# Local attention of a four-layer transformer program: q, k and v from split float32r products, the shifted input brought by DMA

## The chip, the cores and the metric

The kernel runs on one core of a Trainium2 chip. The metric is the device time of one execution in microseconds, median of several runs. Engines: TensorE (PE), VectorE (DVE), ScalarE (ACT), GpSimd (POOL) and SyncE (SP), which here only issues DMAs.

## The reference, cut to what matters

Four layers follow one another on x of 16 sequences of 256 tokens and 128 features: a linear attention, a local transformer of depth 2, a causal attention of 16 heads, and a mixture of 8 experts. The change is in the local transformer. One of its layers is:

```
def _layer(x, wqkv, qs, ksc, wo, lg, lb, w1, b1, w2, b2):
    h = shift_token(x)            # features 64..127 come from the token before, token 0 gets zero
    qkv = h @ wqkv                # 128 -> 3 x 512
    q, k, v = ...                 # 8 heads of 64
    q = l2norm(q) * qs; k = l2norm(k) * ksc
    q, k = rotary_xpos(q, k)
    o = local_attention(q, k, v)  # window 64, softmax
    x = x + o @ wo
    h = shift_token(x); h = layernorm(h) * lg + lb
    h = h @ w1 + b1; a, g = split(h); h = a * gelu(g)
    return x + h @ w2 + b2
```

## The kernel before

The program holds x in SBUF, features on partitions, in M.xb[:, 0] and M.xb[:, 1] (layer 0 of the local transformer reads the first, layer 1 the second; each sequence's result goes to the second). Its stages follow each other: `linear_attention` (to 207 us), `local_transformer` (207 to 1193 us, two layers, each an attention over 16 sequences and a feed-forward part over 8 blocks of 512 tokens), `causal_attention`, `experts`. Every engine has its own program; all order between engines is by semaphores with counts.

In the linear attention POOL only adds a bias to x_tok, once per sequence (line 167), when a DMA has brought it. wqkv of both layers is loaded at the very start into M.b_wqkv, c_w (the causal weights) into M.c_w.

In the local attention a sequence is worked in four slots c = 0 to 3, one for each pair of heads. `over_local` writes out the order: sequences 0 and 15 apart, the 14 between in a loop over two. Each engine's `slot` interleaves the work of three sequences: the attention of sequence s, the projection of s+1 and s+2. What matters here:
- POOL, line 493, `shift`: two copies of 64 partitions, M.xb to h_fea[u], the second one token later; done in slot 3 for sequence s+2 and in the prologue for sequences 0 and 1. Then `rotate_k` (lines 508 to 513: three multiplications, an addition) in slot 3 (tile 1) and in slot 1 (tile 0), and `normalise` (line 519) in every slot, which in slot 1 comes ahead of rotate_k and in slot 3 behind it.
- PE, line 562, `project`: h_fea as weights, 512 columns of wqkv for q and 512 for k, in slot 1 (tile 1 of s+1) and in slot 3 (tile 0 of s+2). Line 571, `values`: 512 columns for v, in slots 0 and 1. A sequence has six such products of 512 columns, a layer 96. PE's order in slot 3 is: score, turn_q, weigh, turn_k, project, turn. In slot 0: score, values, weigh, turn. In slot 1: score, turn_q, weigh, values, project, turn, turn_k. In slot 2: score, project_o, weigh, turn.
- DVE: invert (line 878), mask (four operations, line 871), in slot 0 then rotate_q and sum_squares (855, 857, 845, 847), take_turned (884), scale_k (852); in slot 2 scale_k and rotate_q behind the mask.
- ACT: takes q, k, v and the turned weights out of PSUM, exponents, squares, roots.
- SP, line 473: table_scale; then per layer wo, w1, w2 and cols, the last three when the layer before has written its output.

The bank R (R_BANK) is shared by v, the turned q and k, and the output projection; r_filled and r_read count its uses in order. The tables must be made (tables_ready) before POOL starts on layer 0. At the end of the stage POOL splits c_w into M.c_w_hi and M.c_w_lo (lines 549 to 553) for the causal layer, after its own last rotation (line 548). The feed-forward part of a layer starts with centring (PE, lines 684 and 685), squares and roots (ACT, 809 to 816) and normalisation (DVE, lines 938 and 939); PE's centring of block b needs the normalised block b - 4.

A split product exists elsewhere in the program: `in_three` in the causal layer and lines 1481 to 1483 in the experts, on float32r operands, one MATMUL each where a float32 product takes two.

Of the kernel before, what the change touches and what calls it, by code (L numbers as in the profile page):

```python
# [5 lines left out]
F32 = mybir.dt.float32  # L6
# [7 lines left out]
P = 128  # L14
# [83 lines left out]
def linear_attention(nc, M, dram):  # L98
# [4 lines left out]
    with ctx:  # L103
# [31 lines left out]
        biased, spare = sem("a_biased"), sem("a_spare")  # L135
# [23 lines left out]
        def _(pool):  # L159
            pool.sem_inc(biased, C)  # L160
            pool.wait_ge(M.ready_a, M.READY_A)
            gate(pool, spare)
            with pool.Fori(0, SEQ // 2) as i:
                for u in range(2):
                    pool.wait_ge(x_tok_loaded[u], i * 16 + 16)
                    gate(pool, spare)
                    nc.gpsimd.tensor_tensor(x_tok[u][:, :, :], x_tok[u][:, :, :], M.a_bo[:, :].unsqueeze(1).broadcast_to([P, TILES, DIM]), ALU.add).then_inc(biased, 1)

# [212 lines left out]
def local_transformer(nc, M, dram):  # L381

    ctx = ExitStack()
    with ctx:
# [8 lines left out]
        h_fea = [sb(f"b_h{u}", [P, TOK]) for u in range(2)]  # L393
        sq = sb("b_sq", [P, 2 * INNER])
# [23 lines left out]
        h_ready, qk_made = sem("b_h_ready"), sem("b_qk_made")  # L418
# [55 lines left out]
        def _(sp):  # L474
            sp.dma_start(table_scale[:, :, :, :], dram["b_table_scale"].partition_broadcast(P)).then_inc(table_loaded, 16)
            with sp.Fori(0, LAYERS) as l:
# [5 lines left out]
                sp.dma_start(cols[:, :], dram["b_cols"][bass.ds(l, 1), :, :].rearrange("l p n -> p (l n)")).then_inc(ffn_loaded, 16)  # L482

        @block.gpsimd
        def _(pool):
            for s in (h_ready, k_rotated, weights_ready):
                pool.sem_inc(s, C)
# [5 lines left out]
            def shift(l, s, u, v_place):  # L493
                if v_place is not None:
                    pool.wait_ge(r_filled, C + v_place + 1)
                pool.wait_ge(k_rotated, C + tile(l, s, 0) - 2)
                gate(pool, spare)
                nc.gpsimd.tensor_copy(h_fea[u][0:64, :], M.xb[0:64, l, bass.ts(s, TOK)]).then_inc(h_ready, 1)
                pool.wait_ge(h_ready, C + 2 * (l * SEQ + s) + 1)
                gate(pool, spare)  # L500
                nc.gpsimd.tensor_copy(h_fea[u][64:P, 1:TOK], M.xb[64:P, l, bass.ds(s * TOK, TOK - 1)]).then_inc(h_ready, 1)  # L501
                pool.wait_ge(h_ready, C + 2 * (l * SEQ + s) + 2)
                gate(pool, spare)
# [17 lines left out]
            def prologue(l):  # L521
                shift(l, 0, 0, None)
                shift(l, 1, 1, None)
# [3 lines left out]
            def slot(l, s, u, c, past, ahead):  # L527
                if c == 3 and ahead:
                    shift(l, s + 2, u, r_place(l, s, "v1"))
# [18 lines left out]
            pool.wait_ge(k_rotated, C + LAYERS * SEQ * TILES)  # L548
# [7 lines left out]
        def _(pe):  # L556
# [4 lines left out]

            def project(l, s, u, j):
# [1375 lines left out]
```

## Time and profile before

| | us |
|---|---|
| median of 3 runs (2272.86 to 2281.81) | 2280.11 |
| profiled execution | 2271.63 |
| its span, first to last instruction | 2269.8 |
| PE busy (85% of the span) | 1939.2 |
| DVE busy | 1290.2 |
| ACT busy | 1120.1 |
| POOL busy | 771.6 |

The profile shows one execution. "Busy" is the time in which an engine had an instruction running. The ends of matmuls are modelled, so for PE the starts are the better measure. The granted clock of TensorE is given as a share of full speed: 1.00 is 2.4 GHz and 0.50 is 1.2 GHz. In a timeline row the number in brackets is how long the engine stood idle before it, and behind the arrow is what ended that wait.

### The profile page before, as it was taken

Reading aid. Unit: us, or ns where it says so; the run is one execution under the profiler, and the core shown is the slowest. Engines: PE = TensorE matmul, PEld = TensorE weight load, DVE = VectorE, ACT = ScalarE, POOL = GpSimd, SP = SyncE. Lnnn points to the kernel's source line nnn. Section 1 sums busy time; section 2 is a strip of 40 time slices with the busy share of each in tenths; the row PEclk is TensorE's granted clock in tenths of the full one; section 3 lists DMA queues with packets and bytes.
Section 4 is the critical chain, followed back from the end, with each engine's and each line's share of the span. In section 5 each row is a group of like instructions: output and inputs, shape, how many; then the busy total and the mean of one; then the engine's idle time right before and its main releaser. Section 6 shows DMA issues by size and latency. Waiting matters only on the chain. (4 is left out here: it accounts for less than half of the span.)

```text
span 2269.8 us, 43502 instructions
## 1 busy us (share of the span) xinstructions
PE 1939.2 (85%) x12450; PEld 1394.3 (61%) x12450; DVE 1290.2 (57%) x4628; ACT 1120.1 (49%) x3511; POOL 771.6 (34%) x985
## 2 busy tenths in 40 slices
PE   3765788888897788888897998989998899999997
PEld 2543455555433555555435766667766689898897
DVE  4775566666433666666335666666666555444434
ACT  3443566666532666666525565656565544111111
POOL 0001456566301665656303344434344300000240
PEclk8776899999997999999999999999999999999999
DMA  3001000000000000000002000000000000000000
GB/s 110 28 18 33 1 0 0 0 0 0 5 0 10 0 0 0 0 0 0 0 0 77 1 0 0 0 0 0 0 0 0 1 1 1 1 6 5 5 5 19
DMA packets 15407, 18.61 MB, mean 8 GB/s; under 512 B 1776, under 2 KB 13680, under 8 KB 14832
## 3 DMA queue, kind: packets, MB, share of 16 engines
q1 hardware_dynamic: 15344, 17.86, 2.4%
q8 instruction: 28, 0.46, 0.1%
q14 instruction: 35, 0.29, 0.0%
HBM read 15.76 MB, written 2.10 MB: 8 GB/s over the span
## 5 line engine op out<-in xcount | busy, mean ns | idle before, releaser
L1032 POOL TENSOR_TENSOR c_prob<-c_prob,c_inv_sum 128x256 f32<-128x256 f32 (+1 forms) x256 | 206.1, 826 | 361.2 <-DVE c_inv_sum L1317 361.2
L1225 ACT ACTIVATE c_prob<-c_prob,c_neg 128x128 f32<-128x128 f32 (+1 forms) x512 | 226.7, 445 | 127.3 <-DVE c_neg L1326 127.3
L519 POOL TENSOR_TENSOR b_prob<-b_prob,b_inv_sum 128x256 f32<-128x256 f32 (+1 forms) x256 | 178.9, 720 | 269.3 <-DVE b_inv_sum L878 269.3
L746 ACT ACTIVATE b_prob<-b_prob,b_neg 128x128 f32<-128x128 f32 (+1 forms) x512 | 212.1, 417 | 16.9 <-DVE b_neg L871 16.9
L1326 DVE CUSTOM_DVE_ANT_0 c_prob<-banks,mask_c 128x128 f32<-128x128 f32 (+1 forms) x512 | 152.1, 353 | 93.4 <-PE banks L1093 93.4
L871 DVE CUSTOM_DVE_ANT_0 b_prob<-banks,d_w,b_root 128x128 f32<-128x128 f32 (+1 forms) x512 | 165.5, 379 | 44.8 <-PE banks L606 41.2
L1550 PEld LDWEIGHTS banks<-d_w,d_hid 128*128 128x128 f32 x1536 | 179.0, 193 | 3.4
L1550 PE MATMUL banks<-d_w,d_hid 128*128 128x128 f32 x1536 | 179.1, 276 | 0.0
L1597 ACT ACTIVATE d_hid<-banks 128x512 f32<-128x512 f32 x96 | 57.2, 598 | 231.0 <-PE banks L1483 230.5
L884 DVE COPY b_prob_t<-banks 128x384 f32<-128x384 f32 x128 | 71.3, 557 | 166.1 <-PE banks L615 166.1
L628 PE MATMUL banks<-b_prob_t,b_v 128*64 128x256 f32 (+1 forms) x1024 | 113.5, 342 | 36.5 <-ACT b_o_fea L756 36.4
L568 PE MATMUL banks<-b_wqkv,b_h 128*128 x256 | 129.0, 629 | 11.0 <-POOL b_h L501 11.0
L1093 PE MATMUL banks<-c_qk 64*128 64x128 f32 (+1 forms) x1024 | 118.8, 350 | 12.6 <-DVE c_qk L1311 12.0
L628 PEld LDWEIGHTS banks<-b_prob_t,b_v 128*64 128x64 f32 x1024 | 65.9, 138 | 100.1 <-issue 42.5
L1311 DVE COPY c_qk<-banks 128x512 f32<-128x512 f32 x128 | 88.4, 690 | 67.4 <-PE banks L1077 67.4
L615 PEld LDWEIGHTS banks<-ident,b_prob 128*128 128x128 f32 x768 | 87.4, 142 | 51.3 <-issue 47.3
L615 PE MATMUL banks<-ident,b_prob 128*128 128x128 f32 x768 | 109.9, 280 | 7.6 <-POOL b_prob L519 7.6
L1481 PE MATMUL banks<-d_x_lo,d_w_hi 128*128 128x512 f32 x256 | 107.1, 418 | 9.5 <-DVE d_hid L1712 3.7
L1102 PE MATMUL banks<-ident,c_prob 128*128 128x128 f32 x768 | 108.1, 278 | 2.8 <-POOL c_prob L1032 2.8
L1740 POOL CAST d_x_hi<-xb 128x512 fp32r (+1 forms) x8 | 5.1, 634 | 308.5 <-PE banks L1483 308.0
L606 PE MATMUL banks<-b_k_fea,b_q_fea 64*128 64x128 f32 (+1 forms) x1024 | 105.2, 324 | 1.2 <-DVE b_neg L871 1.2
L1483 PE MATMUL banks<-d_x_hi,d_w_lo 128*128 128x512 f32 x256 | 101.5, 397 | 0.0
(253 smaller groups left out, 4648.4 us busy)
## 6 DMA issues: line engine op xcount, KB each, us to landing
d_w<-in_d_w SPq DMA_DIRECT2D x2, 2048.0 KB, 10.7
x_fea<-in_x_fea SPq DMA_DIRECT2D x16, 128.0 KB, 2.2
x_tok<-in_x SPq DMA_DIRECT2D x16, 128.0 KB, 2.2
b_wqkv<-in_b_wqkv SPq DMA_DIRECT2D x1, 1536.0 KB, 7.8
d_w<-in_c_w SPq DMA_DIRECT2D x1, 1536.0 KB, 11.0
out_x<-b_wo SPq DMA_DIRECT2D x4, 256.0 KB, 2.2
out_x<-a_wkv SPq DMA_DIRECT2D x4, 256.0 KB, 2.3
b_w<-in_b_w SPq DMA_DIRECT2D x2, 341.0 KB, 3.4
```

What stands on the lines that cost most here:

```text
L519: nc.gpsimd.tensor_tensor(w, w, inv_sum[c % 2][:, :, j:j + 1].broadcast_to([P, 2, b - a]), ALU.mult).then_inc(weights_ready, 1)
L568: last = mm(bank(Q_BANK + part), h_fea[u][:, j * P:(j + 1) * P], M.b_wqkv[:, l, part * INNER:(part + 1) * INNER], start=True, stop=True)
L615: last = nc.tensor.transpose(bank(b)[:, t * P:(t + 1) * P], prob[c % 2][:, h, t * P:(t + 1) * P], M.ident[:, :])
L628: last = mm(bank(PV)[h * LO_D:(h + 1) * LO_D, at], v_tok[u][:, j, g * LO_D:(g + 1) * LO_D], prob_t[c % 2][:, h, weights], start=(j == 0), ...
L746: a(w, w, ACT.Exp, bias=neg[c % 2][:, k:k + 1], scale=-1.0, accum_out=row_sum[c % 2][:, h, j:j + 1]).then_inc(exped, 1)
L871: v.tensor_tensor_reduce(prob[c % 2][:, h, lo:hi], bank(SCORES + h)[:, a:b], M.mask_b[:, a:b], root[u][:, j, 2 * c + h:2 * c + h + 1], 3e3 ...
L1032: nc.gpsimd.tensor_tensor(w, w, inv_sum[c % 2][:, :, j:j + 1].broadcast_to([P, 2, b - a]), ALU.mult).then_inc(S["weights_ready"], 1)
L1093: last = mm(bank(SCORES + h)[:, at], qk[c % 2][rows, 0, queries], qk[c % 2][rows, 1, 0:keys], start=True, stop=True)
L1102: last = nc.tensor.transpose(bank(b)[:, t * P:(t + 1) * P], prob[c % 2][:, h, t * P:(t + 1) * P], M.ident[:, :])
L1225: a(w, w, ACT.Exp, bias=neg[c % 2][:, k:k + 1], scale=-1.0, accum_out=row_sum[c % 2][:, h, j:j + 1]).then_inc(S["exped"], 1)
L1326: v.tensor_tensor_reduce(prob[c % 2][:, h, lo:hi], bank(SCORES + h)[:, lo:hi], M.mask_c[:, lo:hi], -1.0, 3e38, ALU.add, ALU.min, neg[c % 2 ...
L1550: last = mm(bank(4 + e % 2)[:, t * P:(t + 1) * P], hid[e % 2][:, k, t * P:(t + 1) * P], M.d_w2[:, e, k, :], start=(k == 0), stop=(k == KF ...
```

## The change

- q, k and v are each made by three products on float32r parts instead of one float32 product: hi x lo, hi x hi, lo x hi, in the same bank (`in_three`, used by `project` and `values`).
- wqkv is split once, by POOL during the linear attention: a cast and a subtraction of 192 columns per sequence. The parts M.b_w_hi and M.b_w_lo lie in the memory of M.c_w_hi and M.c_w_lo.
- The shift is no longer made by POOL's two copies; SP issues two DMAs from M.xb to h_fea per sequence (64 partitions each), when sequence n-2 has been split and all earlier loads have landed. In layer 0 all of SP's loads but the first now stand behind the wait for the tables.
- POOL's `split_h` takes the place of `shift`: a cast of h to float32r (128 x 256) and a subtraction (128 x 256).
- The split of c_w waits for r_filled of the whole stage, as the memory is in use until then.

```diff
@@ linear_attention, POOL
+            W_CUT = LAYERS * 3 * LO_H * LO_D // SEQ
+            pool.wait_ge(M.loaded_b, M.LOADED_B)
+
+            def split_w(i, n):
+                cut = lambda w: w[:, :, :].rearrange("p l c -> p (l c)")[:, bass.ts(n, W_CUT)]
+                nc.gpsimd.tensor_copy(cut(M.b_w_hi), cut(M.b_wqkv)).then_inc(w_high, 1)
+                pool.wait_ge(w_high, n + 1)
+                gate(pool, spare)
+                nc.gpsimd.tensor_tensor(cut(M.b_w_lo), cut(M.b_wqkv), cut(M.b_w_hi).bitcast(F32), ALU.subtract)
...
                     nc.gpsimd.tensor_tensor(x_tok[u][:, :, :], x_tok[u][:, :, :], M.a_bo[:, :].unsqueeze(1).broadcast_to([P, TILES, DIM]), ALU.add).then_inc(biased, 1)
+                    split_w(i, 2 * i + u)
@@ local_transformer
+        h_hi, h_lo = ([sb(f"b_h_{part}{u}", [P, TOK], F32R) for u in range(2)] for part in ("hi", "lo"))
@@ SP
             sp.dma_start(table_scale[:, :, :, :], dram["b_table_scale"].partition_broadcast(P)).then_inc(table_loaded, 16)
+            sp.wait_ge(tables_ready, 3 + LAYERS)
             with sp.Fori(0, LAYERS) as l:
...
                 sp.dma_start(cols[:, :], dram["b_cols"][bass.ds(l, 1), :, :].rearrange("l p n -> p (l n)")).then_inc(ffn_loaded, 16)
+                with sp.Fori(0, SEQ // 2) as i:
+                    for u in range(2):
+                        n = l * SEQ + 2 * i + u
+                        sp.wait_ge(h_split, C + n - 1)
+                        gate(sp, spare)
+                        sp.wait_ge(h_loaded, 32 * n)
+                        gate(sp, spare)
+                        sp.dma_start(h_fea[u][0:64, :], M.xb[0:64, l, bass.ts(2 * i + u, TOK)]).then_inc(h_loaded, 16)
+                        sp.dma_start(h_fea[u][64:P, 1:TOK], M.xb[64:P, l, bass.ds((2 * i + u) * TOK, TOK - 1)]).then_inc(h_loaded, 16)
@@ POOL
-            def shift(l, s, u, v_place):
+            def split_h(l, s, u, v_place):
                 if v_place is not None:
                     pool.wait_ge(r_filled, C + v_place + 1)
-                pool.wait_ge(k_rotated, C + tile(l, s, 0) - 2)
+                pool.wait_ge(h_loaded, 32 * (l * SEQ + s) + 32)
                 gate(pool, spare)
-                nc.gpsimd.tensor_copy(h_fea[u][0:64, :], M.xb[0:64, l, bass.ts(s, TOK)]).then_inc(h_ready, 1)
-                pool.wait_ge(h_ready, C + 2 * (l * SEQ + s) + 1)
+                nc.gpsimd.tensor_copy(h_hi[u][:, :], h_fea[u][:, :]).then_inc(h_high, 1)
+                pool.wait_ge(h_high, C + l * SEQ + s + 1)
                 gate(pool, spare)
-                nc.gpsimd.tensor_copy(h_fea[u][64:P, 1:TOK], M.xb[64:P, l, bass.ds(s * TOK, TOK - 1)]).then_inc(h_ready, 1)
-                pool.wait_ge(h_ready, C + 2 * (l * SEQ + s) + 2)
-                gate(pool, spare)
+                nc.gpsimd.tensor_tensor(h_lo[u][:, :], h_fea[u][:, :], h_hi[u][:, :].bitcast(F32), ALU.subtract).then_inc(h_split, 1)
...
-            pool.wait_ge(k_rotated, C + LAYERS * SEQ * TILES)
+            pool.wait_ge(r_filled, C + LAYERS * R_USES)
@@ PE
+            def in_three(out, h, w):
+                mm(out, h[0], w[1], start=True, stop=False)
+                mm(out, h[0], w[0], start=False, stop=False)
+                return mm(out, h[1], w[0], start=False, stop=True)
...
                 if j == 0:
-                    pe.wait_ge(h_ready, C + 2 * (l * SEQ + s) + 2)
+                    pe.wait_ge(h_split, C + l * SEQ + s + 1)
...
-                    last = mm(bank(Q_BANK + part), h_fea[u][:, j * P:(j + 1) * P], M.b_wqkv[:, l, part * INNER:(part + 1) * INNER], start=True, stop=True)
+                    last = in_three(bank(Q_BANK + part), [h[u][:, j * P:(j + 1) * P] for h in (h_hi, h_lo)],
+                                    [w[:, l, part * INNER:(part + 1) * INNER] for w in (M.b_w_hi, M.b_w_lo)])
...
-                mm(bank(R_BANK), h_fea[u][:, j * P:(j + 1) * P], M.b_wqkv[:, l, 2 * INNER:3 * INNER], start=True, stop=True).then_inc(r_filled, 1)
+                in_three(bank(R_BANK), [h[u][:, j * P:(j + 1) * P] for h in (h_hi, h_lo)],
+                         [w[:, l, 2 * INNER:3 * INNER] for w in (M.b_w_hi, M.b_w_lo)]).then_inc(r_filled, 1)
@@ program
+        M.b_w_hi, M.b_w_lo = (w[:, :, :].rearrange("p w c -> p (w c)").rearrange("p (l c) -> p l c", l=LAYERS) for w in (M.c_w_hi, M.c_w_lo))
```

## Rows read from the trace of the kernel before

**Rows 1.** Busy time by engine, granted clock (PEclk), DMA share, GB/s: one steady sequence.

```profile
400.00:422.80 22.80, 20.03 (x135) 12.78 (x132) 15.32 (x56) 15.13 (x52) 14.08 (x19) 1.00 0.00 0
```

**Rows 2.** Timeline of PE in that sequence: start us, duration us, engine, line, operation.

```profile
400.83 1.88 PE L568 MATMUL banks<-b_wqkv,b_h 128*128 x4
402.55 0.82 PE L615 MATMUL banks<-ident,b_prob 128*128 128x128 f32 x6
...
409.74 0.87 PE L628 MATMUL banks<-b_prob_t,b_v 128*64 128x256 f32 x8 [1.19 <-ACT b_o_fea L756]
...
415.26 0.65 PE L588 MATMUL banks<-ident,b_rot 128*128 128x128 f32 x4 [1.22 <-POOL b_rot L513]
...
423.62 1.88 PE L568 MATMUL banks<-b_wqkv,b_h 128*128 x4
```

**Rows 3.** Timeline of DVE and POOL in the same sequence.

```profile
404.41 0.35 DVE L871 CUSTOM_DVE_ANT_0 b_prob<-banks,d_w,b_root 128x128 f32<-128x128 f32 x1 [0.28 <-PE banks L606]
...
413.87 1.26 POOL L513 TENSOR_TENSOR b_rot<-b_rot 128x512 f32<-128x512 f32 x1
...
418.25 0.40 POOL L501 COPY b_h<-xb 64x255 f32 x1 [0.25 <-POOL b_h L498]
...
419.00 1.28 POOL L508 TENSOR_TENSOR b_rot<-b_k_unit,b_tables 128x512 f32<-128x512 f32 x1 [0.35 <-DVE b_k_unit L852]
```

**Rows 4.** Timeline of PE in the experts: two split products of 512 columns.

```profile
1903.81 0.40 PE L1482 MATMUL banks<-d_x_hi,d_w_hi 128*128 128x512 f32 x1
...
1904.04 0.40 PE L1483 MATMUL banks<-d_x_hi,d_w_lo 128*128 128x512 f32 x1
```

**Rows 5.** Groups by line, POOL: busy us, mean ns; idle us before them.

```profile
L1041 POOL TENSOR_TENSOR d_w_lo<-d_w,d_w_hi (+1 forms) x16 | 11.6, 726 | 4.0 <-POOL d_w_hi L1038 4.0
L167 POOL TENSOR_TENSOR x_tok<-x_tok,a_bo 128x256 f32<-128x256 f32 x16 | 11.4, 725 | 184.8 <-DMA x_tok<-in_x 184.7
...
L1038 POOL CAST d_w_hi<-d_w (+1 forms) x16 | 6.4, 398 | 0.0
```

**Rows 6.** Timeline at the start of the two layers: PE's first projection, SP's DMA issues.

```profile
215.11 3.78 PE L568 MATMUL banks<-b_wqkv,b_h 128*128 x4 [8.33 <-POOL b_h L501]
...
705.14 0.33 SPq L480 DMA_DIRECT2D b_w<-in_b_w  x1
...
706.26 0.33 SPq L482 DMA_DIRECT2D b_cols<-in_b_cols  x1
...
706.77 2.66 PE L568 MATMUL banks<-b_wqkv,b_h 128*128 x4 [2.71 <-POOL b_h L501]
```

**Rows 7.** DMA issues of the page: KB each, median us from issue to landing.

```profile
x_fea<-in_x_fea SPq DMA_DIRECT2D x16, 128.0 KB, 2.2
...
b_w<-in_b_w SPq DMA_DIRECT2D x2, 341.0 KB, 3.4
```

**Rows 8.** Timeline after layer 1's attention: POOL's split of c_w, start of the feed-forward part.

```profile
1093.92 2.77 POOL L549 TENSOR_SCALAR d_w<-d_w 128x1024 f32<-128x1024 f32 x1
...
1099.22 1.99 PE L596 MATMUL banks<-b_o_fea,b_wo 128*128 128x256 f32 x8 [0.66 <-ACT b_o_fea L756]
1099.59 6.67 POOL L553 TENSOR_TENSOR c_w_lo<-d_w,c_w_hi 128x3072 fp32r<-128x3072 f32 x1
...
1109.38 0.49 DVE L939 TENSOR_SCALAR b_rot<-b_rot,b_cols  x1
...
1113.16 1.02 PE L684 MATMUL banks<-xb,center 128*128 x2
```

**Rows 9.** Timeline in layer 0's first sequences: a DVE operation beside one of POOL.

```profile
254.16 1.26 POOL L513 TENSOR_TENSOR b_rot<-b_rot 128x512 f32<-128x512 f32 x1
254.90 0.56 DVE L847 TENSOR_SCALAR b_ss<-b_ss 128x16 f32<-128x16 f32 x1
```

**Rows 10.** The instructions of line 847: duration in ns, shortest/median/longest.

```profile
L847 DVE TENSOR_SCALAR b_ss<-b_ss x64: 174/175/561, 221.3 to 1066.8; 128x16 f32<-128x16 f32 x64
```

**Rows 11.** Busy time by engine, as rows 1: a stretch of the causal layer.

```profile
1260.00:1272.00 12.00, 9.56 (x67) 6.81 (x63) 8.37 (x38) 6.96 (x26) 3.31 (x5) 0.86 0.00 1
```

More of the change, by code:

```diff
@@ L134, in linear_attention @@
         x1_stored = sem("a_x1_stored")
-        biased, spare = sem("a_biased"), sem("a_spare")
+        biased, spare, w_high = sem("a_biased"), sem("a_spare"), sem("a_w_high")
         own_v = [sem(f"a_vector_steps{k}") for k in range(4)]
@@ L417, in local_transformer @@
         tables_ready, table_loaded = sem("b_tables_ready"), sem("b_table_loaded")
-        h_ready, qk_made = sem("b_h_ready"), sem("b_qk_made")
+        h_loaded, h_high, h_split, qk_made = sem("b_h_loaded"), sem("b_h_high"), sem("b_h_split"), sem("b_qk_made")
         squared, summed, rooted = sem("b_squared"), sem("b_summed"), sem("b_rooted")
@@ L482, in _ @@
                 sp.dma_start(cols[:, :], dram["b_cols"][bass.ds(l, 1), :, :].rearrange("l p n -> p (l n)")).then_inc(ffn_loaded, 16)
+                with sp.Fori(0, SEQ // 2) as i:
[7 more added lines that the diff above has]
+                        sp.dma_start(h_fea[u][64:P, 1:TOK], M.xb[64:P, l, bass.ds((2 * i + u) * TOK, TOK - 1)]).then_inc(h_loaded, 16)
         @block.gpsimd
         def _(pool):
-            for s in (h_ready, k_rotated, weights_ready):
+            for s in (h_high, h_split, k_rotated, weights_ready):
                 pool.sem_inc(s, C)
@@ L521, in prologue @@
             def prologue(l):
-                shift(l, 0, 0, None)
-                shift(l, 1, 1, None)
+                split_h(l, 0, 0, None)
+                split_h(l, 1, 1, None)
                 for j in range(TILES):
@@ L528, in slot @@
                 if c == 3 and ahead:
-                    shift(l, s + 2, u, r_place(l, s, "v1"))
+                    split_h(l, s + 2, u, r_place(l, s, "v1"))
                 if c == 3 and ahead is not None:
```

## The prediction

> **What bounds the kernel now.** I read the page first, for the shares. TensorE (PE) is the busiest engine, but the change touches only the two attention stages of the local transformer, so I cut one steady sequence (two tiles, 22.8 us) out of layer 0. There [rows 1] PE is busy for 20.03 of 22.80 us at full clock, VectorE 15.32, ScalarE 15.13, GpSimd (POOL) 14.08. That looks like a PE bound, and shorter products would then pay in full. The order of events says something narrower. In [rows 2] the reader is to see that PE stands still twice per sequence: 1.19 us before the weighing at 409.74 (for ScalarE's copy of the outputs), and 1.22 us before the turn of k at 415.26 (for POOL's rotation). In [rows 3] the second wait is traced: VectorE starts the masks at 404.41, as soon as PE has scored, and runs without a break into the q rotation, the sum of squares and the scaling of k; POOL then normalises and rotates, its last addition ending at 413.87 + 1.26 = 415.13, and PE goes on at 415.26. The loop that sets the period is therefore: the projection of slot 3, the turn of weights, the scores, VectorE's run of slot 0, POOL's rotation, the turn of k, the scores of slot 2, VectorE, the turn of q, ScalarE's copy, the turn of k, and the next slot-3 projection at 423.62. Of the six products of a sequence only the two of slot 3 lie on that loop. The four others (two for v, two of slot 1) stand in front of a wait that some other engine ends.
>
> **The change, part by part.**
> 1. Products. A float32 product of 512 columns takes two MATMULs; a projection (two products) takes 402.55 - 400.83 = 1.72 us from its first start to the next work [rows 2]. Split products of 512 columns start 0.23 us apart [rows 4], so six take 1.38 us, and about 0.03 more for the first: 1.41, a gain of 0.31 us. On the loop stand 14 slot-3 projections per layer (the last two sequences have none): 28 x 0.31 = 8.7 us off. Bounds: with 0.1 us extra at a first start 6.7; if the first is free, 28 x 0.34 = 9.5. The other four products of a sequence gain some 0.7 us that goes into the two waits; I cost it at nothing. What is late next is what is late now, VectorE and POOL.
> 2. POOL in slot 3. The two shift copies take 0.40 each with a gap of 0.25 between (1.05 us; the second stands in [rows 3]). They become a cast and a subtraction of 128 x 256: 0.40 and 0.73 by the same forms elsewhere [rows 5], with the same gap 1.38 us, 0.33 more. The cover: at present POOL is free at 418.65 and the rotation waits until 419.00, for VectorE. Moreover slot 1 has three of the shorter products (0.5 us), so VectorE's reciprocal and with it POOL's normalisation before the split come earlier by more than the loop does. Cost 0. Were that cover gone it would be 28 x 0.33 = 9.2 us.
> 3. The shift by DMA in the steady part. SyncE is asked for sequence s+2 as soon as s has been split, a whole period of 22.8 us ahead; a DMA of 128 KB on this queue lands 2.2 us after issue [rows 7]. Nothing waits. Cost 0; if it did show, POOL's split would wait, and behind it the rotation and then PE.
> 4. The shift at each layer's start. Here nothing is ahead. In layer 1 the queue issues w1 at 705.14, and cols at 706.26, so 0.56 us apart [rows 6]; the two halves of h follow to about 707.4 and land at 709.6; waking, cast, gap and subtraction take 1.6 us more; PE starts at 711.3 in place of 706.77, 4.6 us later. In layer 0 SyncE now waits for the tables, where POOL waits, and puts wo, w1, w2 and cols ahead of h. PE starts there at 215.11 [rows 6], some 1.5 us after that release (two copies and their gaps); five steps of 0.56, a start and a landing make 5.1, the split 1.6: 6.7 less 1.5, 5.2 us later. Together +9.8. Bounds: h queues behind the layer's weights, and those landed after 3.4 us in place of 2.2 [rows 7]: up to 2 x 1.2 = 2.4 more. Below: POOL's copies were no part of the loop elsewhere, so no gain.
> 5. The products of a layer's start. At 215.11 a projection takes 3.78 us against 1.88 in the steady part: PE is at the lower of its two clock levels. A projection there gains about 0.68. Three are exposed per layer. The first of layer 1 ran partly fast (2.66 us) because the feed-forward stage had just ended [rows 6]; it will come later, after the drop, and gains nothing; the third ends as the clock returns and gains half. Together I take 2.4 off; bounds 0 and 4.1 (six at 0.68).
> 6. Splitting wqkv in the first stage. 16 casts and 16 subtractions of 192 columns, by three quarters of [rows 5] 0.30 and 0.55 us, on an engine that idles 184.8 us there waiting for DMAs. The work of a pair starts with its bias and lasts 2 x (0.73 + 0.30 + 0.25 + 0.55) = 3.7 us, which is over before VectorE comes to that pair's operations from SBUF to SBUF. Cost 0; bound above 16 x 0.3 = 5 if VectorE meets it. The new wait for wqkv precedes a bias that is needed much later.
> 7. The split of c_w moves. It waited for POOL's own rotations and now waits for the last bank of layer 1, that is for the output projection at 1099.22, ending near 1101.3 [rows 8]. Now it begins at 1093.92 and its subtraction at 1099.59, 5.7 us behind; from 1101.3 on, the subtraction runs from 1107.0 to 1113.7 in place of ending at 1106.3. The needed result is far off. But VectorE's scalar operation of line 939 at 1109.38 would fall into the subtraction. That such an operation waits out a POOL operation is seen in [rows 9]: line 847 beside POOL's addition takes 0.56 us and ends with it at 255.4, where its median is 0.175 [rows 10]. So the first hn is ready at 1114.2; PE's centring of block 4, now at 1113.16, needs it: 1.0 us later, and the stage after it keeps that. +1.0; bounds 0 and 4.3.
>    The Trainium skill (SBUF — State Buffer, Who interferes with whom) says that VectorE and GpSimd share one pair of ports as an exclusive lock, whoever starts first keeping it for the whole instruction. By that rule parts 2 and 6 could also lose, against any VectorE operation in its two-port mode or with two SBUF inputs; the masks read one input from PSUM, so by it too part 2 stays at 0.
>
> **Sum.** -8.7 + 0 + 9.8 - 2.4 + 0 + 1.0 = -0.3 us. The profiled execution took 2271.63 us (span 2269.8) and would take 2271.3. It is 8.5 us under the median of the three runs, 2280.11, which themselves spread over 9; on the median's footing the forecast is 2279.8 us. No change is what can't be told from 0.5% (11.4 us) here.
>
> **The rivals.**
> A. PE is the bound after all: the two waits shrink with PE's own work, and all 192 products pay. Each gains 0.86 - 0.69 = 0.17 us: 32.6 off in place of 8.7, sum -24, 2256 us. For it: 88% busy. Against it: both waits recur in every sequence and end on VectorE, ScalarE and POOL. Chance 0.12.
> B. PE's clock. The waits grow from 1.2 to about 1.7 us, and PE's busy share falls from 88 to about 85%. In the causal stage a stretch of 12 us with PE busy 80% had a granted clock of 0.86 [rows 11]: 0.28 x 12 = 3.4 us at the lower level, in which 1.7 us of work are lost. One such fall in every second sequence costs 14 x 1.7 = 24 us: 2304. It decides where the share of the local stage comes down to the one of that stretch. Against it: 85 is nearer to 88, where the clock was 1.00. [...] Chance 0.08.
> C. POOL's cover in slot 3 is gone (part 2), because the split meets VectorE's operations or lasts longer than its forms elsewhere: +9.2, with the landing times at their bound +11.3 in all: 2291. Chance 0.10; half of that over the line of 0.5%.
> D. The DMA does not delay a layer's start, since something else there ends later: -10 us, 2270. Against it: PE's start is released by POOL's copy in both layers. Chance 0.05.
>
> **Numbers.** The forecast has 0.65. Faster by over 0.5% takes A, half of D and 0.02 of the forecast's lower end: 0.17. Slower takes B, half of C and 0.03 of its upper end: 0.16. Within 0.5%: 0.67. The range, 2264 to 2292 us, adds the bounds of parts 1, 4, 5 and 7 on either side, and takes in C and D, not A or B.
>
> **What would show it.** Right, if a steady sequence lasts 22.5 us in place of 22.8, with PE's waits before the weighing and the turn of k grown to 1.4 and 1.7 us; if PE's first product comes 5 us later in both layers, released by POOL's subtraction, which was released by a DMA; if line 939's first operation in layer 1 is long, ending with POOL's 6.7 us subtraction. Wrong, if a period is 21.8 us (A), if the granted clock of the local stage is under 1.00 (B), if POOL's rotation no longer waits for k_unit in slot 3 (C), or if the split waits for h_loaded inside the loop.

## The result, and the profile after

The changed kernel takes 2298.57 us (median of 4 runs, 2295.47 to 2301.64), the kernel before in the same comparison 2277.85 us (median of 4, 2272.86 to 2281.81). The ratio is 1.0092, 95% interval 1.0066 to 1.0118: slower by 0.9%. The forecast was 2279.8 us with a range to 2292; rival B, a clock that falls, had named 2304.

The profiled execution took 2301.64 us, against 2271.63 before. From the page of the changed kernel, the busy times and the DMA issues of the shift:

```profile
span 2299.8 us, 44215 instructions
PE 1946.8 (85%) x12642; PEld 1459.7 (63%) x12642; DVE 1294.1 (56%) x4628; ACT 1118.6 (49%) x3511; POOL 797.4 (35%) x1017
...
b_h<-xb SPq DMA_DIRECT2D x32, 64.0 KB, 2.0
b_h<-xb SPq DMA_DIRECT2D x32, 63.8 KB, 2.0
```

PE got cheaper products and is busy for longer (1939.2 before). That is the first sign that its instructions ran at another clock. To see where, I cut both spans at the same events and took differences (us):

| stretch | before | after | difference |
|---|---|---|---|
| linear attention | 206.8 | 205.2 | -1.6 |
| to the first projection, layer 0 | 8.3 | 12.7 | +4.4 |
| attention, layer 0 | 397.5 | 404.5 | +7.1 |
| feed-forward, layer 0 | 91.7 | 91.7 | 0 |
| to the first projection, layer 1 | 2.6 | 8.5 | +5.9 |
| attention, layer 1 | 394.6 | 404.6 | +10.0 |
| feed-forward, layer 1 | 91.7 | 94.2 | +2.5 |
| all behind it | 1076.8 | 1078.5 | +1.7 |

The attention stages, where the loop was to win 8.7 us, lose 17.1. A window row shows a stretch (columns as in [rows 1]: stretch, its length, then busy time and instructions of PE, of PE's weight loads (PEld), DVE, ACT and POOL, granted clock, DMA share, GB/s). First 338 us of steady sequences of layer 0, in the kernel before:

```profile
262.00:600.00 338.00, 296.30 (x1962) 189.42 (x1959) 221.34 (x800) 225.40 (x764) 204.36 (x261) 1.00 0.00 0
```

The changed kernel: the same stretch, one sequence of it without a fall (so I call a drop of the granted clock to its lower level), and two stretches around a fall:

```profile
262.00:600.00 338.00, 291.57 (x1988) 211.99 (x1986) 217.50 (x780) 216.12 (x729) 207.44 (x258) 0.95 0.02 5
...
405.80:428.30 22.50, 19.24 (x142) 14.05 (x140) 15.10 (x54) 15.12 (x52) 14.42 (x20) 1.00 0.02 6
...
322.90:328.00 5.10, 3.38 (x24) 2.61 (x24) 2.04 (x4) 3.04 (x9) 4.38 (x6) 0.99 0.00 0
328.00:331.50 3.50, 3.50 (x15) 2.59 (x12) 2.44 (x11) 2.41 (x11) 2.37 (x5) 0.52 0.00 0
```

The granted clock of the stage went from 1.00 to 0.95. It isn't a little lower everywhere: it is 1.00 in a whole sequence (405.80), and about the lower of its two levels, 1.2 of 2.4 GHz (0.52), in the 3.5 us from 328.00. What stands before such a fall is seen in the timeline of PE (start, duration, operation; in brackets its idle time before, and who ended it), first a sequence that has one:

```profile
324.51 0.82 PE L642 MATMUL banks<-ident,b_prob 128*128 128x128 f32 x6
327.05 0.65 PE L615 MATMUL banks<-ident,b_rot 128*128 128x128 f32 x4 [1.72 <-POOL b_rot L533]
327.63 1.20 PE L633 MATMUL banks<-b_k_fea,b_q_fea 64*128 64x128 f32 x8
328.76 3.25 PE L623 MATMUL banks<-b_o_fea,b_wo 128*128 128x256 f32 x8
...
405.83 0.47 PE L583 MATMUL banks<-c_w_lo,b_h_hi 128*128 x1
...
407.31 0.82 PE L642 MATMUL banks<-ident,b_prob 128*128 128x128 f32 x6
...
414.50 0.87 PE L655 MATMUL banks<-b_prob_t,b_v 128*64 128x256 f32 x8 [1.21 <-ACT b_o_fea L783]
...
420.03 0.65 PE L615 MATMUL banks<-ident,b_rot 128*128 128x128 f32 x4 [1.72 <-POOL b_rot L533]
420.61 0.82 PE L633 MATMUL banks<-b_k_fea,b_q_fea 64*128 64x128 f32 x8
421.37 1.99 PE L623 MATMUL banks<-b_o_fea,b_wo 128*128 128x256 f32 x8
...
428.30 0.48 PE L583 MATMUL banks<-c_w_lo,b_h_hi 128*128 x1
```

From 405.83 on it is a sequence that has none. The stop before the turn of k is 1.72 us in both (1.22 in [rows 2]). Behind it the scores take 1.20 in one and 0.82 in the other, the output projection 3.25 and 1.99. The sequence without a fall is as forecast: 428.30 - 405.83 = 22.47 us from projection to projection, in place of 22.8, and the projection itself 407.31 - 405.83 = 1.48 (forecast 1.41; 1.72 in [rows 2]). That is 0.24 us less; most of the rest of the 0.33 lies just ahead of it, where its first product starts 0.41 to 0.44 us behind the turn of k in place of 0.49.

I counted the sequences from POOL's first rotation product to that of the next, 14 steady ones per layer. Before, all 28 take 22.8 to 22.9 us. After, 8 take 22.5, 18 take 24.0 to 24.1 and two 23.5 to 23.6. The long ones come in rows of up to seven, with three short ones between such rows. The stop before the turn of k is 1.72 to 1.73 us in all 28, the short ones too.

### The profile page after: what moved, and what is told of

Read it like the earlier page. It is cut to its first block and busy times, and to the rows that moved or that the text cites. A ratio compares the mean times of both kernels' runs of the same rounds, so it can differ in the third digit from the quotient of the medians.

```text
span 2299.8 us, 44215 instructions
## 1 busy us (share of the span) xinstructions
PE 1946.8 (85%) x12642; PEld 1459.7 (63%) x12642; DVE 1294.1 (56%) x4628; ACT 1118.6 (49%) x3511; POOL 797.4 (35%) x1017
## 5 line engine op out<-in xcount | busy, mean ns | idle before, releaser
L633 PE MATMUL banks<-b_k_fea,b_q_fea 64*128 64x128 f32 (+1 forms) x1024 | 112.9, 342 | 1.5 <-DVE b_neg L898 1.1
L583 PE MATMUL banks<-c_w_lo,b_h_hi 128*128 x192 | 89.0, 464 | 23.7 <-POOL b_h_lo L523 21.4
L779 ACT ACTIVATE b_prob_t<-banks 128x384 f32<-128x384 f32 x128 | 62.6, 489 | 90.0 <-PE banks L642 89.9
```

Source lines behind the costliest of these rows:

```text
L633: last = mm(bank(SCORES + h)[:, a:b], q_fea[u][rows, c, queries], k_fea[u][rows, c, keys], start=True, stop=True)
```

## The experiments

Three explanations fit this so far. **The stop**: the clock falls because one stop of PE (a time in which it stands idle), the one before the turn of k, grew from 1.22 to 1.72 us. **The share**: it falls because PE works less in the stage as a whole (296.30 of 338 us above are 87.7%, 291.57 are 86.3%), wherever its stops lie; that is how rival B had put its deciding point. **The products**: it falls because of split products as such, a different kind of work for PE. A fourth question is the shift: what the DMA's late start costs and what it buys.

### Filling the long stop, with six products and with two

To the changed kernel, extra split products into bank R, whose result nobody reads, between the turn of the weights and the turn of k (the other kernel has range(6)):

```diff
+            def fill(u, place):
+                pe.wait_ge(r_read, C + place)
+                for _ in range(2):
+                    mm(bank(R_BANK), h_hi[u][:, 0:P], M.b_w_hi[:, 0, 0:INNER], start=True, stop=True)
...
                 if c == 1 and ahead:
+                    fill(1 - u, at("k0"))
                     turn_k(l, s + 1, 0, at("k0"))
```

> The changed kernel with six extra split products (512 columns, into bank R, overwritten afterwards) on PE in slot 1, after the turn of weights and before the wait for POOL's rotation; nothing is left out, work is added. Theory 1 (the clock falls because PE stands still too long and too often in a sequence, in slot 1 above all): the granted clock of the steady part goes back to 1.00, every period is 22.5 us or a little over, in place of 18 periods of 24.0; the time is about 27 us less than the changed kernel's, 2270 to 2276. Theory 2 (the float32r products themselves count too little for the clock, whatever the waits): the fill is of the same kind, so the clock stays at 0.93 and periods of 24.0 remain; the time is the same or higher, 2295 to 2310. Theory 3 (the loss is not the clock, but DMA or POOL in the loop): no change of the long periods.

> As the run before with two extra products in place of six (0.46 us, about what the split products of slot 1 had given up). Theory 1: if the length of the stop decides, the wait is back near 1.25 us as before the change, and the clock is 1.00 with periods of 22.5 us: 2270 to 2278. If PE's total work in a sequence decides, two may be too few: some periods of 24.0 remain, 2280 to 2295. Theory 2: no change, 2295 to 2305.

One run each: 2270.84 us with six, 2272.19 with two, beside 2273.43 for the kernel before. All steady sequences of both take 22.4 to 22.5 us. The windows of the one with six, then of the one with two:

```profile
262.00:600.00 338.00, 305.37 (x2147) 222.67 (x2148) 224.47 (x813) 226.30 (x769) 213.40 (x266) 1.00 0.02 5
```

```profile
262.00:600.00 338.00, 292.27 (x2091) 212.11 (x2090) 224.65 (x813) 226.92 (x770) 213.46 (x266) 1.00 0.02 5
```

The timeline of PE in the kernel with two:

```profile
413.38 0.71 PE L605 MATMUL banks<-c_w_hi,b_h_hi 128*128 128x512 f32 x2
415.29 0.65 PE L620 MATMUL banks<-ident,b_rot 128*128 128x128 f32 x4 [1.20 <-POOL b_rot L533]
```

Work that is of no use makes the kernel faster: with two products the attention stages take 390.2 and 388.4 us, 30 less in all than in the changed kernel (404.5 and 404.6). With two products the stop is 1.20 us, as in [rows 2] (1.22), and the clock is 1.00; with six it is under 0.3. PE is busy 292.27 us there, in the changed kernel 291.57: a busy share hardly tells the two apart, since the slow instructions count as busy too.

### The kernel before with a longer stop, without any split product

The kernel before, with the tile-1 products of q, k and v cut to 408 of 512 columns. The features from 408 on are left out of that tile.

```diff
-                    last = mm(bank(Q_BANK + part), h_fea[u][:, j * P:(j + 1) * P], M.b_wqkv[:, l, part * INNER:(part + 1) * INNER], start=True, stop=True)
+                    n = 408 if j == 1 else INNER
+                    last = mm(bank(Q_BANK + part)[:, 0:n], h_fea[u][:, j * P:(j + 1) * P], M.b_wqkv[:, l, part * INNER:part * INNER + n], start=True, stop=True)
```

(and the same in `values`)

> The kernel before the change, all float32, with the three products of tile 1 (q, k and v, slot 1) cut from 512 to 408 columns; the other columns are left out. PE's wait for POOL's rotation grows by 0.5 us to 1.74, as in the changed kernel, with no float32r product in the stage. Theory 1: long periods appear (22.8 + 1.5 = 24.3 us) and the granted clock of the stage falls to about 0.93 to 0.97; the time rises by 15 to 30 us over the kernel before, to 2290 to 2305. Theory 2: nothing changes, periods of 22.8, clock 1.00, 2272 to 2282.

One run: 2297.62 us, beside 2273.43. Windows and PE's timeline:

```profile
262.00:600.00 338.00, 291.78 (x1881) 191.55 (x1878) 214.62 (x767) 215.24 (x725) 199.92 (x255) 0.95 0.00 0
...
422.21 0.65 PE L590 MATMUL banks<-ident,b_rot 128*128 128x128 f32 x4 [1.73 <-POOL b_rot L513]
```

The kernel before falls just as the changed one does, 18 of 28 sequences at 24.3 to 24.4 us, once its stop is 1.73. Its products are all float32, and nothing of the split or the DMA is in it. The change's product form is not the cause; that it made the work in front of the stop shorter is.

### The changed kernel with the four other products in float32

```diff
                 for part in range(2):
+                    if j == 1:
+                        last = mm(bank(Q_BANK + part), h_hi[u][:, j * P:(j + 1) * P].bitcast(F32), M.b_w_hi[:, l, part * INNER:(part + 1) * INNER].bitcast(F32), start=True, stop=True)
+                        continue
...
-                in_three(bank(R_BANK), [h[u][:, j * P:(j + 1) * P] for h in (h_hi, h_lo)],
-                         [w[:, l, 2 * INNER:3 * INNER] for w in (M.b_w_hi, M.b_w_lo)]).then_inc(r_filled, 1)
+                mm(bank(R_BANK), h_hi[u][:, j * P:(j + 1) * P].bitcast(F32), M.b_w_hi[:, l, 2 * INNER:3 * INNER].bitcast(F32), start=True, stop=True).then_inc(r_filled, 1)
```

Those four leave the low parts out; the two of slot 3, which lie on the loop, stay split.

> The changed kernel with the four products of a sequence that are not on the loop (v, and q and k of tile 1) made as one float32 product each on the high parts; their low parts are left out. DMA and POOL's work stay as in the changed kernel. Theory 1 and 2 both: clock 1.00, periods of 22.5 us (the slot-3 products still split), time 27 us less than the changed kernel's, 2270 to 2276. Theory 3: the long periods remain, since DMA and POOL are untouched: 2295 to 2302.

One run: 2276.45 us, beside 2273.43, just above the 2270 to 2276 expected. The windows:

```profile
262.00:600.00 338.00, 295.23 (x2015) 196.99 (x2013) 225.31 (x817) 228.62 (x775) 211.89 (x265) 1.00 0.02 5
```

No sequence falls in full (the first of layer 1 takes 23.5, all others 22.5). So the shorter products off the loop gave nothing, as forecast, and took the clock away; the two on the loop give the whole gain. The 3.0 us over the kernel before in this pair are less than such single runs of this kernel can tell from nothing.

### The two extra products in the other stop

The stop and the share are still mixed up in the fills. This kernel has the same two extra products as above, but in slot 1 behind the turn of q, that is in the stop before the weighing (bank of q):

```diff
+            def fill(l, s, u):
+                pe.wait_ge(q_rotated, C + tile(l, s, 1))
+                for _ in range(2):
+                    mm(bank(Q_BANK), h_hi[u][:, 0:P], M.b_w_hi[:, 0, 0:INNER], start=True, stop=True)
...
                     turn_q(l, s + 1, 0, at("q0"))
+                    fill(l, s + 1, 1 - u)
```

> The changed kernel with the same two extra products as in the run that ended the falls, but in PE's other stop, ahead of the weighing of slot 1 (into bank Q, overwritten afterwards). PE's work in a sequence is the same as there; the stop before the weighing shrinks to about 0.9 us, the one before the turn of k stays at 1.7. If a single stop's length decides, periods of 24.0 us remain, as many as in the changed kernel (18 of 28), and the time is 2293 to 2303. If PE's work in a sequence decides, wherever it is put, all periods are 22.5 and the time is 2270 to 2276.

One run: 2302.5 us, beside 2272.35 (median of 11). Windows and timeline:

```profile
262.00:600.00 338.00, 296.31 (x2005) 214.59 (x2005) 217.42 (x774) 216.27 (x731) 207.29 (x258) 0.95 0.02 5
...
418.58 0.87 PE L660 MATMUL banks<-b_prob_t,b_v 128*64 128x256 f32 x8 [0.75 <-ACT b_o_fea L789]
...
424.13 0.65 PE L620 MATMUL banks<-ident,b_rot 128*128 128x128 f32 x4 [1.74 <-POOL b_rot L533]
424.71 1.27 PE L638 MATMUL banks<-b_k_fea,b_q_fea 64*128 64x128 f32 x8
425.91 3.17 PE L628 MATMUL banks<-b_o_fea,b_wo 128*128 128x256 f32 x8
```

The same work, added 5 us ahead of the long stop, shortens the other stop to 0.75 and changes nothing: 18 of 28 sequences are long again. In total PE has here the work of the kernel with two fills in the long stop, and the clock of the changed kernel. That rules the share out.

One thing stays mixed up. Each kernel that shortened the long stop did it by work put directly ahead of it, and each that lengthened it took work away there. Whether it is the length of the stop that counts, or how much PE does in the few microseconds around it, isn't separated by these runs.

### How long a stop is too long

One fill in place of two; and the kernel before cut to 460 columns in place of 408 (columns 460 and up of that tile left out).

```diff
-                for _ in range(2):
+                for _ in range(1):
```

```diff
-                    n = 408 if j == 1 else INNER
+                    n = 460 if j == 1 else INNER
```

> The changed kernel with one extra product in the stop before the turn of k, in place of two or six: PE's stop there is about 1.5 us, between the 1.2 at which no sequence had a fall and the 1.7 at which 18 of 28 had one. If falls come by degrees with the length of the stop, about half as many periods of 24.0 us, 2280 to 2290. If there is an edge between, either none (2270 to 2276) or as many as in the changed kernel (2293 to 2303).

> The kernel before the change, all float32, with the three products of tile 1 cut to 460 columns; the other columns are left out. The stop before the turn of k is about 1.5 us here too. It is to show the same number of long periods (24.3 here) as the split kernel with one extra product, if only the stop's length matters: none and 2272 to 2276, some and 2278 to 2290, or as many as with 408 columns and 2293 to 2300.

One run each: 2269.97 us and 2274.19, beside 2275.56. Windows and PE's timeline in the first, then in the second:

```profile
262.00:600.00 338.00, 289.55 (x2080) 210.93 (x2080) 224.20 (x812) 226.13 (x769) 212.84 (x266) 1.00 0.02 5
...
414.87 0.66 PE L620 MATMUL banks<-ident,b_rot 128*128 128x128 f32 x4 [1.42 <-POOL b_rot L533]
```

```profile
262.00:600.00 338.00, 293.32 (x1953) 189.75 (x1953) 221.22 (x798) 223.51 (x762) 203.76 (x261) 0.99 0.00 0
...
416.02 0.65 PE L590 MATMUL banks<-ident,b_rot 128*128 128x128 f32 x4 [1.49 <-POOL b_rot L513]
```

Of all kernels here the first has the least busy PE, 289.55 us, at a clock of 1.00. Put together by the length of this stop, in kernels of both forms of product (a sequence counts when it is long in full; those that are long in part come below):

| stop, us | kernel | sequences that fall, of 28 |
|---|---|---|
| under 0.3 | six fills | 0 |
| 1.15 to 1.23 | before; two fills; float32 off the loop | 0 |
| 1.37 to 1.44 | one fill | 0 |
| 1.47 to 1.49 | before, 460 columns | 1 |
| 1.70 to 1.76 | after; fills elsewhere; before, 408 columns; copies by POOL (below) | 18, 18, 18, 19 |

The same number had been expected of one fill and of 460 columns; it is 0 and 1. Between 1.49 and 1.70 us nothing was measured, so whether this is an edge or a steep slope isn't shown.

The length of a stop by itself doesn't decide, either. The first k turned in a layer's first steady sequence waits longer than any of these, in most kernels. Here it is in layer 0, first in the kernel before, then in the same kernel with 408 columns, each with the stretch around it:

```profile
255.56 0.65 PE L588 MATMUL banks<-ident,b_rot 128*128 128x128 f32 x4 [2.41 <-POOL b_rot L513]
...
244.00:266.00 22.00, 15.17 (x98) 9.10 (x96) 13.77 (x50) 13.05 (x46) 12.66 (x16) 1.00 0.00 1
```

```profile
256.59 0.65 PE L590 MATMUL banks<-ident,b_rot 128*128 128x128 f32 x4 [2.94 <-POOL b_rot L513]
...
250.00:264.00 14.00, 8.69 (x62) 5.71 (x62) 9.47 (x36) 8.77 (x31) 11.00 (x14) 1.00 0.01 2
```

Stops of 2.41 and 2.94 us at a clock of 1.00, with PE busy for 69% and 62% of the stretch, and no fall; the same in layer 1 (2.42 and 2.92). In the changed kernel the stops there are 2.90 and 2.88 us and the clock falls behind both; with float32 off the loop they are 2.41 us in both layers, and it falls behind the second alone. These falls are what made a first sequence long in part, the two of the changed kernel and the one with float32 off the loop. So a long stop can bring a fall and need not. What the runs show is narrower: in this place of the steady sequence none came with a stop of 1.44 us or less, one with 1.49, and 18 or 19 with 1.70 to 1.76.

### The shift back on POOL

The changed kernel without DMAs: POOL copies as before, then splits.

```diff
-                pool.wait_ge(h_loaded, 32 * (l * SEQ + s) + 32)
+                nc.gpsimd.tensor_copy(h_fea[u][0:64, :], M.xb[0:64, l, bass.ts(s, TOK)]).then_inc(h_copied, 1)
+                pool.wait_ge(h_copied, 2 * (l * SEQ + s) + 1)
+                gate(pool, spare)
+                nc.gpsimd.tensor_copy(h_fea[u][64:P, 1:TOK], M.xb[64:P, l, bass.ds(s * TOK, TOK - 1)]).then_inc(h_copied, 1)
+                pool.wait_ge(h_copied, 2 * (l * SEQ + s) + 2)
```

> The changed kernel without the DMAs: POOL makes the two shift copies as before the change and then splits, in every sequence. The start of each layer comes as in the amended kernel, 8 us in all ahead of the changed kernel. In slot 3 POOL then has 1.3 us of copies and waits more; the cover was counted at about 0.8 us, so the rotation is 0.5 to 0.9 us late and every period grows by that: 23.0 to 23.3 without a fall. With the loop longer and PE's stops so too, the falls remain or grow in number. 2290 to 2310.

One run: 2297.55 us, beside 2272.35. POOL's timeline there, then in the changed kernel:

```profile
422.53 0.39 POOL L512 COPY b_h<-xb 64x256 f32 x1
423.17 0.40 POOL L515 COPY b_h<-xb 64x255 f32 x1 [0.25 <-POOL b_h L512]
...
424.31 0.73 POOL L521 TENSOR_TENSOR b_h_lo<-b_h,b_h_hi 128x256 fp32r<-128x256 f32 x1 [0.18 <-POOL b_h_hi L518]
424.99 1.27 POOL L526 TENSOR_TENSOR b_rot<-b_k_unit,b_tables 128x512 f32<-128x512 f32 x1
```

```profile
422.46 0.73 POOL L523 TENSOR_TENSOR b_h_lo<-b_h,b_h_hi 128x256 fp32r<-128x256 f32 x1 [0.18 <-POOL b_h_hi L520]
423.76 1.28 POOL L528 TENSOR_TENSOR b_rot<-b_k_unit,b_tables 128x512 f32<-128x512 f32 x1 [0.57 <-DVE b_k_unit L879]
```

With the copies POOL goes into the rotation without a pause; in the changed kernel it waits 0.57 us there for VectorE. Without the DMAs the sequences that don't fall take 23.06 us in place of 22.49, so in the steady part the DMA buys some 0.6 us a sequence. At the layer starts the copies buy back what the DMA costs: 8.7 and 4.1 us to the first projection, against 12.7 and 8.5. With the falls there the two nearly cancel: the attention stages are 4.5 us longer than in the changed kernel (407.6 and 406.0), the starts 8.4 shorter, as a long sequence takes 24.0 with either, and of the nine others (seven short, two long in part) the seven show the 0.6.

### A version with all of it

Two fills; the copies by POOL for sequences 0 and 1 of each layer, DMAs from sequence 2 on; POOL's subtraction for c_w in six pieces:

```diff
@@ SP
-                with sp.Fori(0, SEQ // 2) as i:
+                with sp.Fori(0, SEQ // 2 - 1) as i:
...
+                        sp.dma_start(h_fea[u][0:64, :], M.xb[0:64, l, bass.ds((2 * i + u + 2) * TOK, TOK)]).then_inc(h_loaded, 16)
...
@@ POOL, split_h
                 if v_place is not None:
...
+                else:
...
+                    nc.gpsimd.tensor_copy(h_fea[u][0:64, :], M.xb[0:64, l, bass.ts(s, TOK)]).then_inc(h_high, 1)
...
+                    nc.gpsimd.tensor_copy(h_fea[u][64:P, 1:TOK], M.xb[64:P, l, bass.ds(s * TOK, TOK - 1)]).then_inc(h_high, 1)
...
@@ POOL, split of c_w
-            nc.gpsimd.tensor_tensor(M.c_w_lo[:, :, :], M.c_w[:, :, :], M.c_w_hi[:, :, :].bitcast(F32), ALU.subtract)
+            for w in range(3):
+                for p in range(2):
+                    half = slice(p * BANK, (p + 1) * BANK)
+                    nc.gpsimd.tensor_tensor(M.c_w_lo[:, w, half], M.c_w[:, w, half], M.c_w_hi[:, w, half].bitcast(F32), ALU.subtract)
```

> The changed kernel with three amendments: the two extra products in the stop before the turn of k; the input of sequences 0 and 1 of each layer shifted by POOL's copies as before the change, the DMAs only from sequence 2 on; the subtraction for c_w cut into six. Expected: clock 1.00 and periods of 22.45; PE's first product 9.5 us after the linear attention in place of 12.7, and 3.8 us after the feed-forward part in place of 8.5; the second feed-forward part 92 us in place of 94.2. In all some 10 us under the run with the two extra products alone, 2262 to 2268, and 0.3 to 0.8% under the kernel before.

Median of 7 runs 2257.73 us (2255.25 to 2267.94; 2262 to 2268 had been expected), beside 2272.35 (11 runs): ratio 0.9927, interval 0.9913 to 0.9941. It beats the kernel before by 0.7%, and with it the changed one, which stands 0.9% above that kernel. Layer 0's start and the steady stretch:

```profile
217.38 0.79 PE L599 MATMUL banks<-c_w_lo,b_h_hi 128*128 x1 [8.81 <-POOL b_h_lo L536]
...
262.00:600.00 338.00, 293.43 (x2095) 212.86 (x2095) 223.32 (x809) 226.43 (x768) 211.69 (x265) 1.00 0.02 5
```

The stop before the first product is 8.8 us (12.7 in the changed kernel, 8.3 before), in layer 1 4.2 (8.7 in the changed kernel), and the feed-forward part of layer 1 takes 91.7 us again. These rows are from the longest of the seven executions, 2267.94 us; of its 10 us over the median some 6 lie behind the local transformer (1084.8 us in place of 1078.5), and nothing here explains them. The three parts were not timed alone at this precision.

## Why the prediction was wrong, step by step

**What bounds the kernel** held. PE is not the bound: the sequences without a fall gained what the two products on the loop gained, and those in float32 off the loop changed their length by nothing. Rival A (all products pay, 21.8 us) did not appear anywhere.

**Part 1, the loop** was right: 28 x (22.82 - 22.49) = 9.2 us by the mean sequences without a fall, forecast 8.7. Its last sentences failed. "The other four products of a sequence gain some 0.7 us that goes into the two waits; I cost it at nothing." Of these, 0.5 us went into one wait, the turn of k (1.22 to 1.72, which is the 1.7 us forecast for it), and none into the other (the wait before the weighing stayed at 1.21, forecast 1.4), and there it cost the clock. That is the step that failed: a term put at nothing that measured some 27 us. The price is the difference of the periods: 24.01 - 22.49 = 1.52 us a fall. 18 falls are 27.4 us. The first sequence of each layer, long in part by the stop at its start (2.41 before, 2.90 and 2.88 after), adds 2.2, 29.6 in all. With the long stop filled the rest of the forecast stands: no change was forecast, and 2272.19 and 2269.97 us were measured beside 2273.43 and 2275.56.

**Rival B** named this mechanism, with 14 falls of 1.7 us each, 24 us in all, near the 29.6 measured. That the count came near is in part luck, since no row bore out one fall in every second sequence. What failed is its deciding point: "It decides where the share of the local stage comes down to the one of that stretch", a PE busy for 80% at a clock of 0.86 [rows 11]; and 86% being nearer to 88 than to 80, I gave it 0.08. The runs show that the share doesn't decide: with 289.55 and 292.27 of 338 us busy the clock is 1.00, with 291.57 and 296.31 it is 0.95. What the trace of before did have was a single stop of 1.22 us at a clock of 1.00 in each sequence, and a forecast of 1.7 for it. Nothing in that trace showed what a recurring stop of 1.7 us does, and its two stops of 2.4 us at a clock of 1.00 would have spoken for no fall; a chance well over 0.08 was due, and a range that reached past 2304. The range is also not the sum that it names: the bounds of parts 1, 4, 5 and 7 give 2276 to 2290 us, and with D below and C above 2266 and 2299.

The Trainium skill (TensorE: Matmul & The Clock Gate, HAM oscillation — how this bites in real kernels) says that PE falls back to the lower clock at each wait when runs of matmuls of about 2 us alternate with waits of 3 to 5 us for a DMA. Here the falls come with a wait of 1.72 us, at one wait of two and in 18 sequences of 28, so the trace shows the same kind of loss at waits shorter than the page's.

**Part 2** held: POOL's rotation in slot 3 still waits for VectorE (0.57 us in the timeline above), so the split is hidden. Without the DMA the cover is gone, as its last sentence says: some 0.6 us a sequence, where 0.33 had been the figure for the split alone, without the copies. **Part 3** held: the DMA lands 2.0 us after issue, a sequence ahead. Rival C did not occur.

**Part 4** was near: +4.4 and +5.9 us, in all 10.3, forecast 5.2 + 4.6 = 9.8. Layer 1's start in the changed kernel:

```profile
714.06 0.75 DVE L974 SCALAR_TENSOR_TENSOR xb<-banks,b_cols,xb 128x512 f32 x1 [1.34 <-PE banks L730]
...
717.86 0.49 SPq L504 DMA_DIRECT2D b_h<-xb  x1
...
720.90 0.40 POOL L520 CAST b_h_hi<-b_h 128x256 fp32r<-128x256 f32 x1 [105.98 <-DMA b_h<-xb]
...
722.56 0.79 PE L583 MATMUL banks<-c_w_lo,b_h_hi 128*128 x1 [8.65 <-POOL b_h_lo L523]
```

The second half was issued at 717.86 and the cast began at 720.90, 3.0 us later, where 2.2 and the waking had been reckoned, and the step of the queue from cols to h was 0.99 us in place of 0.56 (716.21 to 717.20). The bound for landing behind the layer's weights covered it, but that this is the reason isn't shown: in layer 0, behind the same loads and that of wo, the cast begins 2.1 us after the issue (214.12 to 216.23). Rival D did not occur: POOL's subtraction releases PE in both layers.

**Part 5** can be read only where nothing falls. With two fills the two attention stages take 390.2 and 388.4 us, 7.3 and 6.2 less than before; 14 x (22.82 - 22.44) = 5.3 of each is the loop, and 2.8 are left for the starts and ends of both layers, forecast 2.4 with 4.1 as the bound. Which product gave it wasn't taken apart.

**Part 6** held as far as single executions can tell: the linear attention ends at 205.2 us, before at 206.8. In the profiled executions of the other kernels with the splitting it ends at 206.4 to 208.6, in the two others without it at 205.8 and 207.6, so neither a cost nor the 1.6 us can be told from the spread.

**Part 7** held for its mechanism and was short in sum. DVE and POOL at the end of layer 1's attention in the changed kernel:

```profile
1132.85 6.68 POOL L573 TENSOR_TENSOR c_w_lo<-d_w,c_w_hi 128x3072 fp32r<-128x3072 f32 x1
...
1135.12 4.70 DVE L966 TENSOR_SCALAR b_rot<-b_rot,b_cols  x1
...
1139.97 1.12 PE L711 MATMUL banks<-xb,center 128*128 x2 [0.91 <-DVE b_rot L966]
```

The operation that takes 0.49 us [rows 8] takes 4.70 and ends at 1139.8, with POOL's 6.68 us subtraction (1139.5). PE's centring of block 4 comes 11.81 us behind the first centring, before 10.74 (block 4 in [rows 8]): +1.07, forecast 1.0. This is the exclusive lock which the Trainium skill (SBUF — State Buffer, Who interferes with whom) describes, and the trace agrees: the operation started 2.3 us into POOL's and ended 0.3 us behind it. In the version with the subtraction in six pieces the first two operations of this line take 0.52 and 0.70 us. The other 1.4 of the 2.5 us are again the clock, a little later. The same 12 us of the stage, 23 to 35 us behind its first centring, in the kernel before and in the changed one:

```profile
1125.35:1137.35 12.00, 9.68 (x18) 3.88 (x19) 3.90 (x6) 3.61 (x5) 0.00 (x0) 0.86 0.00 0
```

```profile
1151.14:1163.14 12.00, 8.59 (x13) 3.57 (x14) 3.94 (x6) 4.03 (x6) 0.00 (x0) 0.72 0.00 0
```

PE's wait for line 966 is not what made the clock fall for longer there. The kernel with one fill has the same long operation, and the same stretch (23 to 35 us behind its first centring) at a clock of 0.86:

```profile
1103.89 4.70 DVE L972 TENSOR_SCALAR b_rot<-b_rot,b_cols  x1
...
1119.91:1131.91 12.00, 8.59 (x17) 3.51 (x17) 4.68 (x7) 4.71 (x7) 0.00 (x0) 0.86 0.00 0
```

Its feed-forward part of layer 1 takes 92.6 us, as with six fills, so the long operation costs 0.9 to 1.1. The rest comes and goes between executions: 94.2 in the changed kernel and with two fills, and in layer 0, where there is no such operation, 93.8 us with float32 off the loop and 93.9 in the kernel before with 460 columns, against 91.7 in most. What decides it stays open.

**The sum** once more, with what was measured: -9.2 (loop), +29.6 (falls), +10.3 (starts), -2.8 (products of the starts, by the kernel with two fills), +2.5 (feed-forward of layer 1), -1.6 and +1.7 (the stages around, not explained) make +30.5, against 30.0 between the two spans. Between the medians it is 20.7 us, as the profiled execution of before was among the shortest of its kernel and that of the changed one the longest of its own.

## What to carry to other kernels

A product made cheaper off the loop does not vanish from the time, it lengthens a stop of TensorE; before such time is costed at nothing, list every recurring stop of PE, add to each what the change gives it, and compare each with the same stop as the trace shows it at full clock. A longer stop elsewhere that went without a fall is no proof (2.41 us at the start of a layer here). If a recurring stop grows, reckon with the clock, by the duration of PE's instructions behind the stop at either level, whatever the busy share says. The cure can be as small as one product of 512 columns into a free bank, in the stop; and a DMA that takes over an engine's copy is worth having where it is asked for a whole period ahead, while the first use of a stage is better left to the engine.

## What the runs showed of the hardware that had not been expected

- With one recurring stop of 1.72 us in some 22.5, PE working for 86% of the time, the granted clock came down to its lower level for about 3.5 us at a time, in 18 of 28 sequences; with 1.15 to 1.44 us in the same place, in five kernels, it never did, and with 1.49 us once. At 0.75 us in place of 1.2 for the second stop of the same sequence the falls stay.
- A single stop of 2.41 to 2.42 us (before) and of 2.92 to 2.94 us (before, 408 columns) near the start of a layer had no fall behind it, one of 2.88 to 2.90 us (changed kernel) had one in both layers, and one of 2.41 us (float32 off the loop) in one of the two.
- Which sequences fall is not random from one to the next: rows of up to seven with mostly three without between them in the changed kernel, rows of one to three with mostly one between in the kernel before with 408 columns. What sets that pattern stays open.
- A sequence lasts 24.0 us with a fall, whether it would last 22.49 or 23.06 without one (the changed kernel and the one with POOL's copies); in the kernel before with 408 columns it is 24.3 in place of 22.8.
